# Copying four staged x tiles out of the weight ring early, in an eight-core attention and FFN layer

**Profiler page.** One profiled execution on the slowest core, in us unless ns is written; L12 is line 12 of the kernel. 1 busy time (PEld: TensorE's weight loads), 2 busy tenths in 40 slices (PEclk: granted clock), 3 DMA queues, 4 the chain that ended last, 5 costly groups with the idle time before them and its releaser, 6 DMA issues.

```text
span 3721.8 us, 35941 instructions; the slowest of 8 cores (3709.9 to 3721.8 us)
## 1 busy us (share of the span) xinstructions
PE 2707.6 (73%) x12867; PEld 1270.1 (34%) x12867; DVE 1138.7 (31%) x1996; ACT 805.6 (22%) x1473; POOL 55.9 (2%) x61
## 2 busy tenths in 40 slices
PE   1224499855996499855997589854997579964997
PEld 1112244322443244332443234332443234332443
DVE  3333311343114411343114421343114421243213
ACT  0002311132102321133102421033112421133111
POOL 1000000000000000000000000000000000000000
PEclk9998699967998699967998689966998689976998
DMA  8995122621235022621235022531236012440224
GB/s 218 272 273 158 29 74 93 197 67 50 76 121 201 18 73 81 204 84 40 80 119 198 17 74 74 187 119 34 74 108 208 29 63 85 156 144 29 74 80 141
DMA packets 199439, 411.37 MB, mean 111 GB/s; under 512 B 43064, under 2 KB 55376, under 8 KB 194656
## 3 DMA queue, kind: packets, MB, share of 16 engines
q1 hardware_dynamic: 134784, 306.24, 26.4%
q10 hardware_dynamic: 50624, 94.38, 7.3%
q0 software_dynamic: 13856, 8.44, 1.8%
HBM read 356.57 MB, written 60.82 MB: 112 GB/s over the span
## 4 chain that ended last, share of the span: by engine, by line
PE 61%; DVE 13%; DMA 10%; ACT 9%; issue 4%; another core or an unknown queue 2%; ACTq 0%; DVEq 0%; SPq 0%; POOLq 0%
PE pg L808 19%; PE pu L814 18%; PE pd L884 15%; DMA ring_d<-scr_d 4%; PE pq L513 2%; ACT xh_tm L227 2%; ACT t_sb L768 2%; DVE x_tm L573 2%; PE pkv L513 2%; PE pao L718 2%; PE ptr L236 1%; DMA tfi<-wg 1%; DMA tfi<-wu 1%; DVE y_sb L898 1%
## 5 line engine op out<-in xcount | busy, mean ns | idle before, releaser
L808 PE MATMUL pg<-xhB,ring_g 128*128 128x512 bf16 x3072 | 758.5, 392 | 119.9 <-DMA ring_u<-scr_u 112.4
L884 PE MATMUL pd<-ring_d,h_sb 128*128 128x512 bf16 x3072 | 693.0, 385 | 77.9 <-DMA ring_d<-scr_d 41.6
L814 PE MATMUL pu<-xhB,ring_u 128*128 128x512 bf16 x3072 | 733.7, 382 | 0.0
L830 DVE TENSOR_TENSOR h_sb<-silu_sb,pu 128x512 bf16<-128x512 bf16 x384 | 264.1, 688 | 1155.9 <-ACT silu_sb L825 1155.9
L808 PEld LDWEIGHTS pg<-xhB,ring_g 128*128 128x128 bf16 x3072 | 305.7, 100 | 503.7 <-issue 161.0
L825 ACT ACTIVATE silu_sb<-pg 128x512 bf16<-128x512 f32 x384 | 229.3, 597 | 1132.2 <-PE pu L814 1132.1
L884 PEld LDWEIGHTS pd<-ring_d,h_sb 128*128 128x128 bf16 x3072 | 297.2, 99 | 473.7 <-issue 140.5
L814 PEld LDWEIGHTS pu<-xhB,ring_u 128*128 128x128 bf16 x3072 | 303.8, 99 | 374.2 <-issue 20.9
L513 PE MATMUL pq<-xhB,qkvo 128*128 128x256 bf16 x512 | 110.8, 407 | 217.1 <-ACT v_sb L604 188.8
L236 PE MATMUL ptr<-identb,xh_tm 128*128 128x128 bf16 x1024 | 94.6, 251 | 237.2 <-ACT xh_tm L227 224.6
L898 DVE CAST y_sb<-pd 128x1024 bf16<-128x1024 f32 x64 | 73.9, 1216 | 416.8 <-PE pd L884 416.8
(11 more groups left out here) (78 smaller groups left out, 1357.7 us busy)
## 6 DMA issues: line engine op xcount, KB each, us to landing
ring_d<-scr_d SPq DMA_DIRECT2D x384, 256.0 KB, 2.9
ring_g<-scr_g SPq DMA_DIRECT2D x192, 256.0 KB, 2.7
ring_u<-scr_u SPq DMA_DIRECT2D x192, 256.0 KB, 3.0
qkvo<-scr_q SPq DMA_DIRECT2D x32, 1024.0 KB, 5.9
qkvo<-scr_q SPq DMA_DIRECT2D x64, 512.0 KB, 6.2
out<-ostg ACTq DMA_DIRECT2D x64, 512.0 KB, 4.2
x_tm<-x ACTq DMA_DIRECT2D x36, 512.0 KB, 12.8
xs<-x ACTq DMA_DIRECT2D x28, 512.0 KB, 6.1
```

Of the source, the lines that this page charges most:

```text
L808: P.op("tensor", lambda t, slot=slot, gsl=gsl, nt=nt, kcc=kcc, pg=pg: t.matmul(pg[:, 512 * gsl:512 * gsl + 512], ring_g[:, D * slot + 128 ...
L814: P.op("tensor", lambda t, slot=slot, gsl=gsl, nt=nt, kcc=kcc, pu=pu: t.matmul(pu[:, 512 * gsl:512 * gsl + 512], ring_u[:, D * slot + 128 ...
L830: P.op("vector", lambda v, gsl=gsl, ssl=ssl, hc=hc, nt=nt, pu=pu: v.tensor_mul(h_sb[:, D * hc + 512 * nt:D * hc + 512 * nt + 512], silu_sb ...
L884: P.op("tensor", lambda t, ji=ji, j=j, hf=hf, kcc=kcc, slot=slot, pd=pd: t.matmul(pd[ji][:, 512 * hf:512 * hf + 512], h_sb[:, D * kcc + 12 ...
```

**Starting point.**

| | before |
|---|---|
| time, median of 3 runs | 3729.19 us (3725.53 to 3729.78) |
| profiled execution: its own time / span of its slowest core | 3723.33 us / 3721.8 us |
| spans of the 8 cores | 3709.9 to 3721.8 us |
| busy: PE / DVE / ACT / POOL | 2707.6 (73%) / 1138.7 (31%) / 805.6 (22%) / 55.9 (2%) us |
| mean granted TensorE clock, by core | 0.868 to 0.870 |
| chain that ended last, by engine | PE 61%, DVE 13%, DMA 10%, ACT 9%, issue 4% |
| PE idle ahead of the first gate matmuls, for ring loads | 112.4 us in 8 waits |

**Reference program.**

```python
x = L0_attn_x                                  # [32, 2048, 1024] float32
x = x + _layernorm(attn(_layernorm(x)))        # Q, K, V and O projections, 16 heads;
                                               # scores = sum_d(Q*K) per position, softmax over
                                               # 128 positions of a segment, times V
x = x + _layernorm(ffn(_layernorm(x)))
# ffn: gate = x @ wg.T ; up = x @ wu.T ; (silu(gate) * up) @ wd.T, hidden size 3072
return x
```

**Change tried.** In the tail of a unit's second group each tile 4 to 7 of the next unit is copied from `xs47` into `x_tm`, right behind the residual add that reads the old tile last. The later readers (the transposes of the first layer norm and the second residual) take the tile from `x_tm`, and the first four ring loads of a unit wait for the fourth copy in place of `resid2` of tile 7. The statistics of the first layer norm still read `xs47`.

```diff
--- before.py
+++ after.py
@@ -299,6 +299,13 @@
                 M[("resid4", j)] = vc.n
                 if tb is t_sb:
                     M[("r4t", jsl)] = vc.n
+                if grp == 1 and u + 1 < nu:
+                    P.wait("vector", vc, M[("resid4", j)])
+                    P.wait("vector", dxs[j])
+                    P.op("vector", lambda v, j=j: v.tensor_copy(
+                        x_tm[:, D * j:D * j + D],
+                        xs47[:, D * (j - 4):D * (j - 4) + D]), vc)
+                    M[("x47c", j)] = vc.n
                 if ji > 0:
                     emit_store(u, j - 1, (j - 1) % 4)
                     if u + 1 < nu and grp == 0:
@@ -568,10 +575,8 @@
                 def emit_resid2(j, u=u):
                     jsl = j % 2
                     P.wait("vector", ac, M[("ln2apply", j)])
-                    x1in = (x_tm[:, D * j:D * j + D] if (j < 4 or u == 0)
-                            else xs47[:, D * (j - 4):D * (j - 4) + D])
-                    P.op("vector", lambda v, j=j, jsl=jsl, x1in=x1in: v.tensor_tensor(
-                        x_tm[:, D * j:D * j + D], x1in,
+                    P.op("vector", lambda v, j=j, jsl=jsl: v.tensor_tensor(
+                        x_tm[:, D * j:D * j + D], x_tm[:, D * j:D * j + D],
                         t_sb[:, D * jsl:D * jsl + D], ALU.add), vc)
                     M[("resid2", j)] = vc.n
                     P.wait("vector", vc)
@@ -659,11 +664,9 @@
                         if rr < 2:
                             b2war = M.get(("yevacG1", u - 1), 0)
                             for j in (4 + 2 * rr, 5 + 2 * rr):
-                                s47 = (None if u == 0 else
-                                       xs47[:, D * (j - 4):D * (j - 4) + D])
-                                emit_xhat_tile(j, ptrU, M[("rst1b", u)],
-                                               M.get(("b1_done", u - 1), 0), b2war,
-                                               src=s47)
+                                rb = max(M[("rst1b", u)], M.get(("x47c", j), 0))
+                                emit_xhat_tile(j, ptrU, rb,
+                                               M.get(("b1_done", u - 1), 0), b2war)
                         if rr + 3 < 4:
                             load_wqk(rr + 3)
                     if rr == 3:
@@ -786,7 +789,7 @@
                     if hc not in loaded:
                         loaded.add(hc)
                         if hc < 4:
-                            P.wait("sync", vc, M.get(("resid2", 7), 0))
+                            P.wait("sync", vc, M.get(("x47c", 7), 0))
                         if ("rgu", u, hc - 4) in M:
                             P.wait("sync", tc, M[("rgu", u, hc - 4)])
                         elif u > 0 and hc < 4:
```

**Forecast.** It took TensorE's ring-load waits at gate/up, then ScalarE's program order, as the bound. From 3729 us it took 43 us off for eight gate stages and added 10 us for copies: about 3696, predicted 3695 us, range 3681 to 3711.

**Effect.** Change in run time: -1.2%.

The kernel now takes 3682.84 us against 3729.45 us before (medians of 8 runs each); the ratio of undisturbed runs is 0.9877, with a 95% interval of 0.9859 to 0.9895. That is 46 us less, between 39 and 53. In some executions, whatever the kernel, one die is granted a lower clock and the time is longer; medians count all runs, and everything else here goes by undisturbed executions, for one experiment by the undisturbed die of its trace.

The account below looks back on a forecast made before the run.

Parts of the forecast that it names:

- Faster, near 3695 us, 3681 to 3711: Whole kernel: 3695 us predicted, range 3681 to 3711, chances 0.93 faster, 0.04 same, 0.03 slower.
- Only part of the 14 us wait counts: Gate/up start: TensorE's 14 us wait is not all gain, as ScalarE's Silu and normalization stand behind the last statistics.
- 6.1 us per unit at the gate stage: Gate/up start, eight units: ScalarE's Silu table load starts near 877.6 instead of 883.72, 6.1 us earlier per unit.
- 0.7 us for cold transposes: Transposes after TensorE's idle of about 10 us: low clock takes an estimated 0.7 us off each unit's gain.
- The copies cost 1.5 us per tail: Tail, seven units: three copies before the fourth add, 2.1 us, partly swallowed by a gap; 1.5 us net, about 10 us.
- The bound for a copy as long as the add: Tail, seven units: if the float32 copy takes the add's 1.23 us, the cost is 3.3 us per tail, 23 us.
- The strongest counter-case: Transposes of tiles 4 and 5: full 14 us wait moves there, job 1 cold, copies 23 us: 3752 us; slower 0.03.

**Why the prediction was right, and which term was too small.**

The main cause of the measured gain: the first weight loads of the gate/up stage no longer wait for the last use of an x buffer at the same address. So the loads and the 16 matmuls of job 0, the stage's first, left the path between the last residual add of the attention part (tile 7) and job 0's product (Silu of gate, times up). That stretch fell from 12.7 to 5.6 us in the mean of eight units, 57 us in all; the copies gave back 8 to 10 us of it. With the copies alone, and the loads held back as before, the kernel was 0.23% slower than before. Point by point:

1. **Faster, near 3695 us, 3681 to 3711.** Right: 3682.8 us, but at the lower edge. The interval of the measured gain, 39 to 53 us, reaches down to 3676 us, so that it fell inside the range is partly luck.
2. **Only part of the 14 us wait counts.** Right, and the step that mattered most. The wait of 14 us per unit was TensorE's own; ScalarE was held until 3.6 us after the start of the last residual add by its statistics, and reached its Silu's table load next. The gain is the distance from there to the old table load, about 7 us. Releasing the loads about 59 us later than the change does, after tile 6's residual add, left TensorE waiting 57.8 us for weights and cost nothing that the times show (ratio to the kernel before 0.9866, against 0.9877) and 0.45 us per unit in the traces.
3. **6.1 us per unit at the gate stage, less 0.7 us for cold transposes, 43 us in all.** Too small; this is the mis-sized term: it measured 7.1 us, 57 us in all. Two errors of one direction. First, the 6.1 us were read from one unit of one core, near the shortest: there the stretch from the last residual add to job 0's product was 11.8 us, while the mean of 64 (8 units, 8 cores) was 12.7 us, with values from 11.7 to 15.3 us. The larger part of the spread is job 0's own matmuls, which start at the low clock and leave it sooner or later: they took 4.96 to 6.57 us, 5.65 in the mean and 5.02 in the unit that was read. The rest is their start, which hangs on the weight loads: 4.64 to 7.55 us behind the add, 4.98 in the mean and 4.67 in that unit. A later unit of the same core, in the kernel before:

```profile
2149.38 3.57 PE L808 MATMUL pg<-xhB,ring_g 128*128 128x512 bf16 x8 [14.83 <-DMA ring_u<-scr_u]
2152.74 2.85 PE L814 MATMUL pu<-xhB,ring_u 128*128 128x512 bf16 x8
2155.67 1.28 ACT L825 ACT_TABLE_LOAD   x1 [8.65 <-PE pu L814]
```

   Job 0 starts 5.97 us behind the add here, and its eight `pu` matmuls span 2.85 us; in the unit that was read, as in unit 1 of the changed kernel, 1.89 us. After the change job 0 is off the path and this spread is gone: the stretch is 5.62 or 5.63 us in 56 of 64 cases, and never above 5.76 us. Second, the 0.7 us for transposes at the low clock: the 16 transposes ahead of job 1 do take longer, 2.14 us in every case against 1.94 us in the mean before, but that is 0.2 us, and from their start to job 1's Silu it takes 6.69 us after and 7.06 us before. From job 0's product to job 2's it takes 18.57 us after and 18.69 us before, so the longer gap cost nothing.
4. **The copies cost 1.5 us per tail, 10 us in all.** Right: 1.49 us at the eviction that waits for the fourth add, 10.4 us in all, of which 1.21 us per tail, 8.5 us, are left at the last residual add of the unit. The bound for a copy as long as the add, 3.3 us per tail, took 0.4 us off for the gap where the 1.5 us took 0.6 us; nothing hung on it. A copy takes 0.694 us, as the cast of equal shape had suggested; the add, also a candidate, takes 1.22 us. The Trainium skill, page "VectorE: DVE Perf Modes", section "The perf-mode tier table", says that a float32 copy between SBUF tiles runs at twice the rate that a float32 add of two tensors reaches; the trace agrees (0.694 against 1.22 us for 128x1024). With the copies moved behind the four adds the 1.5 us were gone and the kernel took 3671 and 3673 us in its two undisturbed runs.
5. **The strongest counter-case, 3752 us: the wait moves in full to the transposes of tiles 4 and 5, since the clock falls in the longer gap.** It did not. Of about 14 us per unit some 8 moved there (TensorE's waits for normalized tiles grew by about 60 us in all), nearly as the prediction had it, and what holds them was shown: with the normalization of tiles 4 and 5 ahead of the Silu and its table load, the transposes start 1.9 us earlier.

Left open: the second group of the down projection took 0.58 us per unit longer in the profile of the changed kernel (52.45 us against 51.87). Three kernels with the same copies took 51.8 to 51.9 us for it, as the kernel before did, which speaks for scatter; but the one with the normalization moved took 52.14 us on its undisturbed die, like the changed kernel on the same cores (52.12 us). TensorE's waits for the `ring_d` loads were 42 to 52 us per core in the changed kernel's profile, 38 to 44 us before. No run was made to settle it.

**What to carry to other kernels.**

A long wait for data that a buffer's reuse holds back was worth here only the distance to the next engine's own arrival, 7 of 14 us: find what the consumer behind the waiting engine is doing, in its program order, and price up to there. Take that distance over all repetitions and cores, not from one, where a stage starts at the low clock or behind a load. And when copies free a buffer, put them behind the instruction for which another engine waits: here 2.5 us of VectorE work cost 1.2 to 1.5 us per unit in one place and at most 0.1 us in the other.

**What the runs showed of the hardware.**

The low clock at the start of the gate/up stage. The granted clock in stretches of unit 1, kernel before (core 5): the end of the attention rounds, the wait, job 0, a gap of some 3 us with 16 transposes, and job 1 (columns: from and to, length, PE busy and instructions, granted clock as a share of full speed, DMA share, GB/s).

```profile
842.00:867.00 25.00, 10.67 (x46) 0.50 0.00 0
865.00:878.60 13.60, 0.09 (x1) 0.50 0.16 48
878.60:884.00 5.40, 5.02 (x16) 0.73 0.79 269
884.00:888.50 4.50, 1.10 (x16) 0.98 0.00 0
888.50:893.80 5.30, 5.25 (x19) 0.70 0.01 3
```

The same unit in the changed kernel (core 0): job 0, the gap of 10.70 us, most of the transposes, and job 1.

```profile
855.80:861.00 5.20, 5.17 (x17) 0.70 0.00 2
861.00:871.60 10.60, 0.00 (x0) 0.72 0.00 0
871.60:873.20 1.60, 1.41 (x13) 0.50 0.00 0
873.20:878.40 5.20, 5.15 (x21) 0.73 0.01 3
```

Job 0 of the later unit shown above (kernel before, core 5):

```profile
2149.40:2155.60 6.20, 6.19 (x16) 0.58 0.53 200
```

With TensorE busy 10.67 of 25 us the clock stood at 0.50 of full speed, 1.2 GHz, before the wait began, and it stayed there in the wait. So job 0 starts low without any gap ahead of it, too: in the changed kernel it follows the last output projection directly and is granted a mean of 0.70. Job 1 is granted 0.70 behind the short gap and 0.73 behind the long one. But the mean of a job varies from unit to unit, as the 0.58 shows. In the long gap the clock falls to 0.50, where the transposes run; it cost nothing here to lengthen a gap that was already there.

The table load. The Trainium skill, page "ScalarE: Activation LUTs", section "What ACT_TABLE_LOAD costs", gives 1283 ns for the load and about 1380 ns more for a drain. The load took 1.28 us here too, but it started 0.02 us behind the end of the instruction before it, and its Silu 1.30 us after its start; no second part is seen. The 1.9 us that the transposes gained when load and Silu were moved behind them are 1.28 + 0.60 us.
